# A field-interaction tower with 31 instead of 32 blocks of pairs a tile

## The chip, the core and the metric

One core of a Trainium2 chip runs the whole program. Five engines work at once, each through its own list of instructions, and wait for one another by semaphores: TensorE (PE, matrix products into PSUM), VectorE (DVE), ScalarE (ACT), GpSimd (POOL, which here only issues gathers) and SyncE (SP, which issues plain transfers). The metric is the time of one launch in microseconds (us); below it, the span from the first to the last instruction of one profiled execution.

## The reference

For each of 1024 samples 32 fields look up a row of 64 numbers in 32 tables. For each of the 496 pairs of fields i < j a 64x64 matrix K is applied, which gives one number a pair; these 496 numbers and 16 dense features go through three layers.

```python
e = jnp.stack([tbl_0[ids[:, 0]], ..., tbl_31[ids[:, 31]]], axis=1)     # 1024 x 32 x 64
z = jnp.einsum('bne,hne,bnh->bn', e[:, ROW_IDX], kernel, e[:, COL_IDX])  # 496 pairs
h = jnp.concatenate([z, dense_ctx], axis=1)
h = jnp.maximum(h @ W_top1 + b_top1, 0.0)                              # 512
h = jnp.maximum(h @ W_top2 + b_top2, 0.0)                              # 256
y = h @ W_top3
```

## The kernel before

The samples are worked on in 8 tiles of 128. In each tile the pairs are cut into 32 **blocks** of up to 16 pairs, two halves of 8 slots of 64 columns; `PLAN` sets their order. The fields stand turned in `emb_t`: entry m holds field 2m in partitions 0 to 63 and field 2m+1 in partitions 64 to 127, so the two halves of a block use different rows of TensorE and run side by side. A **straight** block (S, `block_u`, L517) holds a field's `emb_t` fixed and streams K past it, in pieces of up to 512 columns: a full block is one piece, a ragged one two (192 and 320 columns, or 64 and 448). A **turned** block (T, L510) holds K fixed, in eight pieces of 128 columns, and streams `emb_t`. Every fp32 product is issued as two passes, so a piece is two pairs of passes, one pass for either half in a pair.

What TensorE leaves in one of three PSUM slots (`u_ps`, `USLOTS`), VectorE multiplies with the lower fields (`multiply`, L421 and L434) and so empties the slot; TensorE may fill a slot again when the use three before is emptied (`slot_free`). Products of S blocks are added up by pair: the last four slots on VectorE (`sum_block`, L444), the others one by one on ScalarE (L342), in a ring of `SRING` = 5 buffers. Products of T blocks are added up on TensorE against `pick_sb` (L532, `pick_sums`, "picks" below) in four portions of four blocks a tile, from a ring of `TRING` buffers.

The three layers of a tile run in the next tile, at block numbers that are written out by hand (`LATE_SPREAD_AT` and on): spread and transposes after block 5, the first layer in two portions after blocks 9 and 13, the second after 18, the last with four picks after 23 (`SUMS_AT`), four picks after 27 (`LATE_SUMS_AT`). ScalarE copies between these steps, in its own list at the same block numbers, behind the sums of the blocks before: `copy_spread`, `hidden1` (L356), `hidden2` (L362), `copy_logit` (L370). All steps share one bank, `side_ps`, so the picks at `LATE_SUMS_AT` wait for `y_copied`, which `copy_logit` tells:

```python
def late_sums(t):
    if t > 0:
        pe.wait_ge(y_copied, t)
    pick_sums(t, PORTION, 2 * PORTION)
```

GpSimd gathers one field after the other (L299) into `emb`; those of tile t wait until a block of the tile before, or of their own, is filled (`GATHER_AT`, `OWN_GATHER_AT`). In tile 0 some wait until a slot is emptied (`FIRST_GATHERS`). Gathered fields are turned by TensorE (`turn_part`, L491) and copied to `emb_t` by VectorE (`copy_turned`, L408), in tile 0 in seven parts (fields 0 to 7, then four at a time) ahead of the blocks in `FIRST_TURN_AT`, later in three parts, the first of them a tile early at `EARLY_TURN_AT`. On VectorE the copy of a part stands just ahead of the multiply of the block that it is listed with.

Of the kernel before, what the change touches and what calls it, by code (L numbers as in the profile page):

```python
# [9 lines left out]
ALU = mybir.AluOpType  # L10
# [4 lines left out]
FIELDS = 32  # L15
EMBED = 64
# [10 lines left out]
SLOTS = 8  # L27
# [6 lines left out]
def full(m, c):  # L34
    return [(m, SLOTS * c, SLOTS, 0)]


def ragged(a):

    m, i = GROUP_PAIRS * a, SLOTS * a  # L40
    return [(m + 1, i, 3, 0), (m + 2, i, 5, 3)], [(m, i, 1, 0), (m + 3, i, 7, 1)]


def plan_blocks():

    order = ["SS", "TSSTSS", "TSTTSTSTSS", "TSTTSTSTSTSTTT"]
    blocks = []
    for a in range(GROUPS):
        x, y = ragged(a)
        fulls = [full(GROUP_PAIRS * a + d, c) for d in range(GROUP_PAIRS) for c in range(a)]  # L50
        group = [*fulls[:2 * a], x, *fulls[2 * a:], y]
        if a == GROUPS - 1:

            group = [*fulls[:2 * a], x, *fulls[2 * a:3 * a], y, *fulls[3 * a:]]
        blocks += zip(group, [kind == "T" for kind in order[a]], strict=True)
    assert all(len(b) == 1 and b[0][2] == SLOTS for b, turned in blocks if turned)
    return blocks
# [15 lines left out]

def part_of(parts, n):

    return next(p for p, (_, stop) in enumerate(parts) if max(m for m, _, _, _ in BLOCKS[n]) < stop)


LOW = SLOTS // 2
# [2 lines left out]
ON_DVE = 4  # L82
USLOTS = 3
SRING = 5
TRING = 11
EMBS = 3

GATHER_AT = [6, 6, 7, 8, 8, 9, 9, 10, 11, 11, 12, 14, 14, 15, 16, 16, 17, 18, 18, 19, 20, 20, 21, 24, 25, 28, 29]  # L90
OWN_GATHER_AT = [0, 1, 1, 2, 3]
FIRST_GATHERS = {16: ("turn", 0, 1), 18: ("u", 0, 2), 20: ("turn", 0, 2), 23: ("u", 0, 4), 24: ("u", 0, 5),
                 27: ("turn", 0, 3), 29: ("u", 0, 6), 31: ("u", 0, 7)}

assert len(GATHER_AT) + len(OWN_GATHER_AT) == FIELDS

# [13 lines left out]

def places(n):

    out = []
    for half in range(HALVES):
        for m, i0, w, at in BLOCKS[n]:
            out += [(half * SLOTS + at + d, i0 + d, 2 * m + half) for d in range(w) if i0 + d < 2 * m + half]
    return out
# [46 lines left out]

FIRST_TURN_AT = {0: 0, 2: 1, 4: 2, 6: 3, 10: 4, 16: 5, 21: 6}
EARLY_TURN_AT = 27
TURN_AT = {5: 1, 13: 2}


# [38 lines left out]
LOGIT = CHUNKS - 1  # L210

# [1 line left out]
def build(nc, ids, tables, k_pairs, dense, w1, b1, w2, b2, w3, ident, pick, out):  # L213
    with ExitStack() as ctx:
# [91 lines left out]
        @block.sync  # L306
        def _(sp):
            by_tile = ids.rearrange("(t p) f -> p t f", p=P)
            sp.dma_start(ids_sb[:, 0], by_tile[:, 0]).then_inc(first_ids_loaded, 16)
            sp.dma_start(id_sb[:], ident).then_inc(id_loaded, 16)  # L310
            sp.dma_start(ids_sb[:, 1:], by_tile[:, 1:]).then_inc(ids_loaded, 16)
            c = 0
            for p, stop in enumerate(K_WITH_PART):
                while c < stop:
                    if c == 1 or (c > 1 and c == K_WITH_PART[p - 1]):
                        first, last = FIRST_PARTS[p]
                        sp.wait_ge(first_gathered[p], 16 * 2 * (last - first))
# [83 lines left out]
        def _(dve):  # L401
# [9 lines left out]
            def multiply(t, n):  # L411
# [3 lines left out]
                if TURNED[n]:  # L415
                    at = t * NT + T_INDEX[n]
                    if at >= TRING:
                        dve.wait_ge(picked, at - TRING + 1)
                    (_, i0, _, _), = BLOCKS[n]
                    low = emb_t[t % 2][:, i0 // 2:i0 // 2 + LOW, :].rearrange("p k b -> p (k b)")  # L420
                    done = nc.vector.tensor_tensor(  # L421
                        prod_t[at % TRING][:].rearrange("p (h x) -> p h x", h=HALVES), u,
                        low.unsqueeze(1).to_broadcast([P, HALVES, BANK]), ALU.mult)
                else:
                    at = t * NS + S_INDEX[n]
                    if at >= SRING:
# [43 lines left out]
        def _(pe):  # L470
# [25 lines left out]
            def block_u(t, n):  # L496
# [203 lines left out]
```

## Time and profile before

| | us |
|---|---|
| median of 3 runs | 409.34 (408.49 to 409.52) |
| the profiled execution | 408.65 |
| its span | 406.8 |
| around the span | 1.85 |

In the rows below a start is in us from the span's start; "x" counts instructions, and an fp32 product counts twice, once for either pass. An instruction's own duration has its latency in it, so neighbours overlap; the chain of waits shows each stretch from one start to the next. Brackets in the timeline hold the idle time before an instruction and what ended it.

### The profile page before, as it was taken

Reading aid. Unit: us, or ns where it says so; the run is one execution under the profiler, and the core shown is the slowest. Engines: PE = TensorE matmul, PEld = TensorE weight load, DVE = VectorE, ACT = ScalarE, POOL = GpSimd, SP = SyncE. Lnnn points to the kernel's source line nnn. Section 1 sums busy time; section 2 is a strip of 40 time slices with the busy share of each in tenths; the row PEclk is TensorE's granted clock in tenths of the full one; section 3 lists DMA queues with packets and bytes.
Section 4 is the critical chain, followed back from the end, with each engine's and each line's share of the span. In section 5 each row is a group of like instructions: output and inputs, shape, how many; then the busy total and the mean of one; then the engine's idle time right before and its main releaser. Section 6 shows DMA issues by size and latency. Waiting matters only on the chain.

```text
span 406.8 us, 13543 instructions
## 1 busy us (share of the span) xinstructions
PE 377.4 (93%) x4528; PEld 275.3 (68%) x4528; DVE 360.1 (89%) x479; ACT 316.7 (78%) x2887; POOL 241.9 (59%) x260
## 2 busy tenths in 40 slices
PE   0477888999999999999999999999999999999997
PEld 0255566687766877687675877677776877678766
DVE  0259998999999999999999999999999999999981
ACT  1158875799859997699859997699959998599972
POOL 5777777777765776467745777457745777510000
PEclk9999999999999999999999999999999999999999
DMA  3576771111111111011101111011100111000000
GB/s 87 180 225 205 264 205 29 28 27 28 28 23 24 27 30 28 18 22 30 30 18 22 27 31 26 21 21 28 28 21 19 29 31 28 16 10 2 2 3 0
DMA packets 14565, 19.53 MB, mean 48 GB/s; under 512 B 7192, under 2 KB 7840, under 8 KB 14496
## 3 DMA queue, kind: packets, MB, share of 16 engines
q0 software_dynamic: 8192, 8.40, 9.5%
q1 hardware_dynamic: 6304, 10.27, 8.0%
q8 instruction: 36, 0.59, 0.6%
q14 instruction: 33, 0.27, 0.2%
HBM read 18.65 MB, written 0.00 MB: 46 GB/s over the span
## 4 chain that ended last, share of the span: by engine, by line
PE 85%; POOL 6%; issue 4%; DVE 3%; DMA 2%; ACT 0%; POOLq 0%
PE u_ps L510 29%; PE u_ps L517 26%; PE side_ps L532 14%; PE side_ps L566 7%; POOL emb L299 6%; PE side_ps L575 3%; PE u_ps L491 3%; DVE prod_t L421 2%; DMA emb<-tbl,ids_sb 2%; PE u_ps L593 1%; PE side_ps L585 1%; PE side_ps L558 1%; PE u_ps L607 0%; DMA ids_sb<-ids 0%; DVE emb_t L408 0%
## 5 line engine op out<-in xcount | busy, mean ns | idle before, releaser
L342 ACT ACTIVATE prod_s<-prod_s 128x64 f32<-128x64 f32 x1408 | 297.2, 403 | 79.6 <-DVE prod_s L434 78.8
L299 POOL DMA_INDIRECT emb<-tbl,ids_sb x256 | 241.7, 944 | 115.2 <-issue 55.2
L342 ACT ACTIVATION_READ_ACCUMULATOR prod_s<-prod_s 128x1 f32 x1408 | 279.7, 317 | 0.0
L434 DVE TENSOR_TENSOR prod_s<-u_ps,emb 128x640 f32<-128x640 f32 (+4 forms) x192 | 157.4, 861 | 14.8 <-PE u_ps L517 14.7
L421 DVE TENSOR_TENSOR prod_t<-u_ps,emb_t 128x1024 f32<-128x1024 f32 x128 | 154.9, 1216 | 6.4 <-PE u_ps L510 6.3
L510 PEld LDWEIGHTS u_ps<-emb_t,k_sb 64*128 64x128 f32 x2048 | 130.4, 190 | 44.2 <-issue 21.8
L510 PE MATMUL u_ps<-emb_t,k_sb 64*128 64x128 f32 x2048 | 137.9, 278 | 5.1 <-DVE prod_t L421 2.3
L517 PE MATMUL u_ps<-k_sb,emb_t 64*128 64x512 f32 (+4 forms) x768 | 139.7, 480 | 2.7 <-DVE emb_t L408 1.5
L517 PEld LDWEIGHTS u_ps<-k_sb,emb_t 64*128 64x128 f32 x768 | 60.5, 192 | 25.6 <-issue 13.0
L532 PE MATMUL side_ps<-prod_t,pick_sb 128*32 128x256 f32 x1024 | 63.3, 382 | 0.0
L444 DVE TENSOR_REDUCE h<-prod_s 128x4 f32<-128x256 f32 x128 | 52.4, 409 | 0.0
L532 PEld LDWEIGHTS side_ps<-prod_t,pick_sb 128*32 128x32 f32 x1024 | 32.0, 109 | 18.6 <-DVE prod_t L421 0.2
L408 DVE COPY emb_t<-u_ps 128x512 f32<-128x512 f32 (+2 forms) x28 | 21.4, 763 | 17.2 <-PE u_ps L491 16.2
L491 PE MATMUL u_ps<-id_sb,emb 64*128 64x64 f32 x256 | 14.5, 239 | 19.2 <-DMA emb<-tbl,ids_sb 19.0
L566 PEld LDWEIGHTS side_ps<-h_t,w_sb 128*128 128x128 f32 x224 | 26.1, 191 | 6.2 <-ACT h_t L351 5.3
L491 PEld LDWEIGHTS u_ps<-id_sb,emb 64*128 64x128 f32 x256 | 10.6, 143 | 28.4 <-issue 18.1
L566 PE MATMUL side_ps<-h_t,w_sb 128*128 128x128 f32 x224 | 28.7, 281 | 0.0
L575 PE MATMUL side_ps<-h_t,w_sb 128*128 128x128 f32 x112 | 14.4, 281 | 0.0
L575 PEld LDWEIGHTS side_ps<-h_t,w_sb 128*128 128x128 f32 x112 | 13.0, 191 | 0.8
L356 ACT ACTIVATE h_t<-side_ps,b_sb 128x128 f32<-128x128 f32 x28 | 8.4, 446 | 0.0
L351 ACT ACTIVATE h_t<-side_ps 128x512 f32<-128x512 f32 x7 | 6.7, 955 | 0.0
L362 ACT ACTIVATE h_t<-side_ps,b_sb 128x128 f32<-128x128 f32 x14 | 5.5, 537 | 0.0
(23 smaller groups left out, 33.4 us busy)
## 6 DMA issues: line engine op xcount, KB each, us to landing
k_sb<-k_pairs SPq DMA_DIRECT2D x16, 512.0 KB, 4.6
emb<-tbl,ids_sb POOLq DMA_INDIRECT x256, 2.4
w_sb<-w SPq DMA_DIRECT2D x1, 1024.0 KB
w_sb<-w SPq DMA_DIRECT2D x1, 512.0 KB
h<-dense SPq DMA_DIRECT2D x8, 8.0 KB
out<-y_row SPq DMA_DIRECT2D x8, 0.5 KB
ids_sb<-ids SPq DMA_DIRECT2D x1, 112.0 KB, 2.3
id_sb<-ident SPq DMA_DIRECT2D x1, 64.0 KB, 2.1
```

Source lines behind the costliest of these rows:

```text
L299: nc.gpsimd.indirect_dma_start(emb[t % EMBS][:, f * EMBED:(f + 1) * EMBED], None, tables[f], bass.IndirectOffsetOnAxis(ap=ids_sb[:, t, f:f ...
L342: done = nc.scalar.activation(slot, slot, ACT.Copy, accum_out=acc_ps[:, t % 2, column:column + 1])
L408: nc.vector.tensor_copy(emb_t[t % 2][:, first:last, :].rearrange("p m (h b) -> p m h b", h=HALVES), turned_half[:, :last - first]).then_in ...
L421: done = nc.vector.tensor_tensor(prod_t[at % TRING][:].rearrange("p (h x) -> p h x", h=HALVES), u, low.unsqueeze(1).to_broadcast([P, HALVE ...
L434: done = nc.vector.tensor_tensor(product[:, :, cols], u[:, :, cols], low.unsqueeze(1).to_broadcast([P, HALVES, w * EMBED]), ALU.mult)
L444: nc.vector.tensor_reduce(h0[t][:, column:column + ON_DVE], product[:, cols].rearrange("p (n e) -> p n e", e=EMBED), AX_X, ALU.add,).then_ ...
L491: done = nc.tensor.transpose(u[:, at:at + P // 2], emb[t % EMBS][rows, 2 * m * EMBED:(2 * m + 2) * EMBED], id_sb[rows, rows])
L510: done = nc.tensor.matmul(u[:, half * BANK + d * P:half * BANK + (d + 1) * P], k_sb[rows, n * BANK + d * P:n * BANK + (d + 1) * P], emb_t[ ...
L517: done = nc.tensor.matmul(u[:, half * BANK + s * EMBED:half * BANK + (s + w) * EMBED], emb_t[t % 2][rows, m], k_sb[rows, n * BANK + s * EM ...
L532: done = nc.tensor.matmul(side_ps[quad:quad + QUAD, :T_CHUNKS].rearrange("p c b -> p (c b)"), pick_sb[:, 30 - 2 * place:62 - 2 * place], p ...
L566: done = nc.tensor.matmul(side_ps[:, m], w1_sb[:, c, m * P:(m + 1) * P], h0_t[:, c], start=(c == 0), stop=(c == 3))
L575: done = nc.tensor.matmul(side_ps[:, m], w2_sb[:, c, m * P:(m + 1) * P], h1_t[:, c], start=(c == 0), stop=(c == 3))
```

## The change

The pairs are cut anew into 31 blocks a tile. The pairs of neighbours (2m, 2m+1), which the ragged blocks carried beside wasted slots, make one straight block, `DIAGONAL`, of sixteen pieces of 64 columns. The six other ragged blocks are full, in pieces of 128 and 384 or of 256 and 256 columns. 16 T blocks stay and 15 S blocks, 12 sums on ScalarE for each. The kinds stand mostly in twos. `TRING` grows from 11 to 13 and `EMBS` falls from 3 to 2. One gather waits on each block, and the hand-written numbers move.

```diff
-def ragged(a):
-
-    m, i = GROUP_PAIRS * a, SLOTS * a
-    return [(m + 1, i, 3, 0), (m + 2, i, 5, 3)], [(m, i, 1, 0), (m + 3, i, 7, 1)]
+def ragged(*pieces):
+
+    block, at = [], 0
+    for m in pieces:
+        first = m // GROUP_PAIRS * GROUP
+        block.append((m, first, 2 * m - first, at))
+        at += 2 * m - first
+    assert at == SLOTS
+    return block
...
+DIAGONAL = [(2 * s + half, s, half) for half in range(HALVES) for s in range(SLOTS)]
...
-    order = ["SS", "TSSTSS", "TSTTSTSTSS", "TSTTSTSTSTSTTT"]
...
+    blocks = [
+        ragged(1, 3), *fulls(4), *fulls(5), ragged(2, 6), *fulls(6), *fulls(7), ragged(5, 7),
+        *fulls(8), *fulls(9), *fulls(10), *fulls(11), ragged(9, 11),
+        *fulls(12), *fulls(13), *fulls(14)[:1], ragged(10, 14), *fulls(14)[1:],
+        *fulls(15)[:1], ragged(13, 15), DIAGONAL, *fulls(15)[1:]]
+    order = "STTSTTS" "STTSSTTSS" "STTSSTTSSTTSSTT"
...
-TRING = 11
-EMBS = 3
-
-
-
-GATHER_AT = [6, 6, 7, 8, 8, 9, 9, 10, 11, 11, 12, 14, 14, 15, 16, 16, 17, 18, 18, 19, 20, 20, 21, 24, 25, 28, 29]
-OWN_GATHER_AT = [0, 1, 1, 2, 3]
+TRING = 13
+EMBS = 2
+
+
+GATHER_AT = list(range(6, NB))
+OWN_GATHER_AT = list(range(FIELDS - len(GATHER_AT)))
 FIRST_GATHERS = {16: ("turn", 0, 1), 18: ("u", 0, 2), 20: ("turn", 0, 2), 23: ("u", 0, 4), 24: ("u", 0, 5),
-                 27: ("turn", 0, 3), 29: ("u", 0, 6), 31: ("u", 0, 7)}
+                 27: ("u", 0, 6), 29: ("turn", 0, 3), 31: ("u", 0, 7)}
...
-FIRST_TURN_AT = {0: 0, 2: 1, 4: 2, 6: 3, 10: 4, 16: 5, 21: 6}
-EARLY_TURN_AT = 27
+FIRST_TURN_AT = {0: 0, 1: 1, 3: 2, 7: 3, 11: 4, 16: 5, 21: 6}
+EARLY_TURN_AT = 26
 TURN_AT = {5: 1, 13: 2}
...
-LATE_SPREAD_AT, HIDDEN1_AT, LATE_HIDDEN1_AT, HIDDEN2_AT, SUMS_AT, LATE_SUMS_AT, SPREAD_AT = 5, 9, 13, 18, 23, 27, 31
-LAST_SPREAD_AT = 29
+LATE_SPREAD_AT, HIDDEN1_AT, LATE_HIDDEN1_AT, HIDDEN2_AT, SUMS_AT, LATE_SUMS_AT, SPREAD_AT = 5, 9, 13, 18, 23, 26, 30
+LAST_SPREAD_AT = 28
...
+                    if BLOCKS[n] is DIAGONAL:
+
+                        by_four = emb[t % EMBS][:].rearrange("p (s f e) -> p f s e", f=4, e=EMBED)
+                        done = nc.vector.tensor_tensor(
+                            product.rearrange("p h (s e) -> p h s e", e=EMBED),
+                            u.rearrange("p h (s e) -> p h s e", e=EMBED), by_four[:, 1:3], ALU.mult)
+                        done.then_inc(slot_emptied, 1)
+                        return
...
+                if BLOCKS[n] is DIAGONAL:
+                    for m, s, half in sorted(DIAGONAL):
+                        rows = slice(half * EMBED, (half + 1) * EMBED)
+                        done = nc.tensor.matmul(
+                            u[:, half * BANK + s * EMBED:half * BANK + (s + 1) * EMBED], emb_t[t % 2][rows, m],
+                            k_sb[rows, n * BANK + s * EMBED:n * BANK + (s + 1) * EMBED], start=True, stop=True)
+                    done.then_inc(slot_filled, 1)
+                    return
```

K is laid out on the host to match.

VectorE's list of the kernel before, tile 0, at the copy of part 3 (fields 16 to 19), which is listed with block 6; block 6 reads part 2 (`prod_s` and `prod_t` are rings of products):

```order
L421 TENSOR_TENSOR prod_t1<-u_ps2,emb_t0 128x1024
L444 TENSOR_REDUCE h0_0<-prod_s3 128x4
L408 COPY emb_t0<-u_ps0 128x256
L434 TENSOR_TENSOR prod_s4<-u_ps1,emb0 128x1024
L434 TENSOR_TENSOR prod_s0<-u_ps2,emb0 128x2x64
L434 TENSOR_TENSOR prod_s0<-u_ps2,emb0 128x2x448
L444 TENSOR_REDUCE h0_0<-prod_s4 128x4
```

VectorE's list of the changed kernel at the same part, which is listed with block 7; block 7 is made from part 3:

```order
L429 TENSOR_TENSOR prod_t3<-u_ps2,emb_t0 128x1024
L450 TENSOR_TENSOR prod_s2<-u_ps0,emb0 128x2x128
L450 TENSOR_TENSOR prod_s2<-u_ps0,emb0 128x2x384
L416 COPY emb_t0<-u_ps1 128x256
L450 TENSOR_TENSOR prod_s3<-u_ps2,emb0 128x1024
L460 TENSOR_REDUCE h0_0<-prod_s2 128x4
L429 TENSOR_TENSOR prod_t4<-u_ps0,emb_t0 128x1024
```

The multiply behind the copy is now of a block that is made from the part just copied; before it was of one that needed only earlier parts. Parts 4 and 5 (blocks 11 and 16) stand in the same way, where the kernel before first needed them at blocks 12 and 18.

ScalarE's list of the kernel before, tile 1, from the copies of the first layer (L356) to the copy of tile 0's result (L370):

```order
L356 ACTIVATE h_t<-side_ps,b_sb 128x128 x4
L342 ACTIVATE prod_s,acc_ps<-prod_s 128x64 x34
L362 ACTIVATE h_t<-side_ps,b_sb 128x128 x2
L342 ACTIVATE prod_s,acc_ps<-prod_s 128x64 x24
L370 ACTIVATE y_row<-side_ps 1x128
L342 ACTIVATE prod_s,acc_ps<-prod_s 128x64 x42
```

The same stretch of the changed kernel, where L364, L370 and L378 are these three copies:

```order
L364 ACTIVATE h_t<-side_ps,b_sb 128x128 x4
L350 ACTIVATE prod_s,acc_ps<-prod_s 128x64 x36
L370 ACTIVATE h_t<-side_ps,b_sb 128x128 x2
L350 ACTIVATE prod_s,acc_ps<-prod_s 128x64 x36
L378 ACTIVATE y_row<-side_ps 1x128
L350 ACTIVATE prod_s,acc_ps<-prod_s 128x64 x48
```

Between the copies of the first layer and that of the result stand 36 + 36 sums in place of 34 + 24, because three S blocks (14, 15, 16) come before the second layer's copies, and three (19, 20, 23) after.

## Rows read from the trace of the kernel before

**Rows 1.** The page: busy time of each engine, share of the span, instructions.
```profile
PE 377.4 (93%) x4528; PEld 275.3 (68%) x4528; DVE 360.1 (89%) x479; ACT 316.7 (78%) x2887; POOL 241.9 (59%) x260
```

**Rows 2.** Busy time by stretch: stretch, length, engines in page order, then granted clock.
```profile
14.00:31.00 17.00, 13.11 (x76) 8.68 (x76) 8.67 (x14) 7.01 (x67) 12.76 (x14) 1.00 0.74 242
36.00:57.00 21.00, 16.85 (x200) 12.15 (x204) 21.00 (x28) 18.01 (x173) 15.82 (x18) 1.00 0.74 229
...
195.00:242.00 47.00, 46.55 (x577) 34.33 (x577) 45.23 (x60) 39.84 (x370) 30.39 (x33) 1.00 0.12 24
```

**Rows 3.** Chain of waits through a tile: start, length, what.
```profile
199.28 0.89 PE u_ps L510 x16
200.18 0.86 PE u_ps L517 x4
...
203.79 0.64 PE u_ps L491 x16
...
214.24 1.23 DVE prod_t L421
...
227.00 0.86 PE u_ps L517 x8
...
232.93 1.84 PE u_ps L517 x12
...
250.33 0.65 PE u_ps L491 x16
```

**Rows 4.** Groups of instructions by shape: line, engine, count, busy us, mean ns, idle before.
```profile
L434 DVE TENSOR_TENSOR prod_s<-u_ps,emb 128x1024 f32<-128x1024 f32 x64 | 77.8, 1216 | 0.3 <-PE u_ps L517 0.2
...
L444 DVE TENSOR_REDUCE h<-prod_s 128x4 f32<-128x256 f32 x128 | 52.4, 409 | 0.0
...
L517 PE MATMUL u_ps<-k_sb,emb_t 64*128 64x64 f32 x128 | 11.4, 257 | 0.0
```

**Rows 5.** Timeline of ScalarE: first layer's copies, and the copy of a result.
```profile
232.04 0.69 ACT L356 ACTIVATE h_t<-side_ps,b_sb 128x128 f32<-128x128 f32 x2
...
246.20 0.29 ACT L370 ACTIVATE y_row<-side_ps 1x128 f32<-1x128 f32 x1
```

**Rows 6.** Timeline of TensorE: four places in tile 0, then picks after block 27 of tile 4.
```profile
21.88 2.08 PE L510 MATMUL u_ps<-emb_t,k_sb 64*128 64x128 f32 x16 [0.52 <-DVE emb_t L408]
23.75 1.92 PE L517 MATMUL u_ps<-k_sb,emb_t 64*128 64x512 f32 x4
...
61.12 1.93 PE L532 MATMUL side_ps<-prod_t,pick_sb 128*32 128x256 f32 x32
64.12 0.71 PE L491 MATMUL u_ps<-id_sb,emb 64*128 64x64 f32 x16 [1.07 <-DMA emb<-tbl,ids_sb]
...
248.40 1.94 PE L532 MATMUL side_ps<-prod_t,pick_sb 128*32 128x256 f32 x32
```

**Rows 7.** Busy time by stretch of ScalarE's sums alone (L342).
```profile
384.00:386.00 2.00, 2.00 (x20) 1.00 0.03 8
```

**Rows 8.** Timeline of VectorE in tile 0.
```profile
26.86 0.41 DVE L408 COPY emb_t<-u_ps 128x256 f32<-128x256 f32 x1
29.45 1.29 DVE L434 TENSOR_TENSOR prod_s<-u_ps,emb 128x384 f32<-128x384 f32 x2 [2.18 <-PE u_ps L517]
```

**Rows 9.** Timeline of GpSimd: a gather that waited, the last one of fields 0 to 15.
```profile
25.50 0.94 POOL L299 DMA_INDIRECT emb<-tbl,ids_sb  x1 [0.46 <-DVE prod_t L421]
...
61.72 0.94 POOL L299 DMA_INDIRECT emb<-tbl,ids_sb  x1 [0.30 <-issue]
```

**Rows 10.** Chain of waits at the end of the last tile.
```profile
392.03 1.86 PE side_ps L532 x32
393.90 1.99 PE u_ps L510 x32
395.88 1.43 PE side_ps L532 x24
397.31 0.37 PE acc_ps L558 x2
```

More of the change, by code:

```diff
@@ L35, in full, with fulls @@
     return [(m, SLOTS * c, SLOTS, 0)]
-def ragged(a):
-    m, i = GROUP_PAIRS * a, SLOTS * a
-    return [(m + 1, i, 3, 0), (m + 2, i, 5, 3)], [(m, i, 1, 0), (m + 3, i, 7, 1)]
-def plan_blocks():
-    order = ["SS", "TSSTSS", "TSTTSTSTSS", "TSTTSTSTSTSTTT"]
[L47 to L57, printed above, removed]
+def ragged(*pieces):
[7 more added lines that the diff above has]
+DIAGONAL = [(2 * s + half, s, half) for half in range(HALVES) for s in range(SLOTS)]
+def plan_blocks():
+    def fulls(m):
+        return [full(m, c) for c in range(m // GROUP_PAIRS)]
+    blocks = [
[4 more added lines that the diff above has]
+    order = "STTSTTS" "STTSSTTSS" "STTSSTTSSTTSSTT"
+    plan = list(zip(blocks, [kind == "T" for kind in order], strict=True))
+    assert all(len(b) == 1 and b[0][2] == SLOTS for b, turned in plan if turned)
+    return plan
 PLAN = plan_blocks()
@@ L74, in part_of @@
 def part_of(parts, n):
-    return next(p for p, (_, stop) in enumerate(parts) if max(m for m, _, _, _ in BLOCKS[n]) < stop)
+    return next(p for p, (_, stop) in enumerate(parts) if max(piece[0] for piece in BLOCKS[n]) < stop)
 LOW = SLOTS // 2
@@ L111, in places @@
 def places(n):
[L113 to L117, printed above, removed]
+    if BLOCKS[n] is DIAGONAL:
+        return [(half * SLOTS + s, 2 * m, 2 * m + 1) for m, s, half in DIAGONAL]
+    return [(half * SLOTS + at + d, i0 + d, 2 * m + half)
+            for half in range(HALVES) for m, i0, w, at in BLOCKS[n] for d in range(w)]
 def act_slots(n):
@@ L251, in build @@
         gathered = [[sem(f"gathered{b}_{p}") for p in range(len(PARTS))] for b in range(EMBS)]
-        k_loaded = [sem(f"k_loaded{c}") for c in range(NB // K_PER_LOAD)]
+        k_loaded = [sem(f"k_loaded{c}") for c in range(K_WITH_PART[-1])]
         issued = sem("issued")
@@ L317, in _ @@
                         sp.wait_ge(first_gathered[p], 16 * 2 * (last - first))
-                    cols = slice(c * K_PER_LOAD * BANK, (c + 1) * K_PER_LOAD * BANK)
+                    cols = slice(c * K_PER_LOAD * BANK, min((c + 1) * K_PER_LOAD, NB) * BANK)
                     sp.dma_start(k_sb[:, cols], k_pairs[:, cols]).then_inc(k_loaded[c], 16)
@@ L504, in block_u @@
                     pe.wait_ge(k_loaded[n // K_PER_LOAD], 16)
+                if BLOCKS[n] is DIAGONAL:
+                    for m, s, half in sorted(DIAGONAL):
[5 more added lines that the diff above has]
+                    return
                 for m, _, w, s in BLOCKS[n]:
@@ L661, in k_by_block @@
 def k_by_block(k):
-    order = np.full((HALVES, NB, SLOTS), PAIRS)
+    blocks = np.empty((HALVES, EMBED, NB, SLOTS, EMBED), k.dtype)
     for n in range(NB):
         for s, i, j in places(n):
-            order[s // SLOTS, n, s % SLOTS] = pair_row(i, j)
-    padded = np.concatenate([k, np.zeros((EMBED, 1, EMBED), k.dtype)], axis=1)
-    return np.concatenate([padded[:, order[half].reshape(-1)].reshape(EMBED, -1) for half in range(HALVES)])
+            pair = k[:, pair_row(i, j)]
+            swapped = BLOCKS[n] is DIAGONAL and s < SLOTS
+            blocks[s // SLOTS, :, n, s % SLOTS] = pair.T if swapped else pair
+    return blocks.reshape(HALVES * EMBED, NB * BANK)
 def kernel(**inputs):
```

## The prediction

> **What bounds the kernel now.** I read the page first: TensorE is busy 93% of the span and VectorE 89% [rows 1]. Shares over the whole span hide the stages, so next the busy time by stretch. In a steady stretch of 47 us TensorE is busy 46.55, VectorE 45.23, ScalarE 39.84, at a granted clock of 1.00, the 2.4 GHz level; between 36 and 57 us, in tile 0, VectorE is busy all 21.00 and TensorE 16.85 [rows 2]. So two engines are almost equally full: TensorE sets the pace of tiles 1 to 7, VectorE that of tile 0. Then the chain of waits: the transposes for the next tile start at 203.79 and again at 250.33, so a tile takes 46.54; between them the chain stays on TensorE but for one step of 1.23 over VectorE, at 214.24 [rows 3]. The first such transposes start at 64.12, after 1.07 of waiting for a gather [rows 6]. The span is thus 64.12, seven times 46.54, and an end of 16.9.
>
> **A tile, TensorE's own work.** From one start to the next a full S block takes 0.86, one of 192 and 320 columns 0.86, one T block 0.89; 1.84 for a full one and one of 64 and 448 leaves 0.98 for the latter [rows 3]. 512 columns in two pairs of passes at 0.86 make 0.84 ns a column and pass, so 448 columns cost 0.75 and the 64 beside them 0.23: 0.115 for a pair of passes that streams 0.054. A T block's eight pairs of 128 columns take 0.111 each. A pair does not go below some 0.11, however few columns it streams. The new neighbours' block is sixteen such pairs: 16 x 0.112 = 1.79. The trace has no such block. Its bounds are 0.86, the pace of columns, and 2.85, the busy time of the 64-column pieces over tile 0 and all (11.4 / 128 x 32) [rows 4]; transposes, which stream 64 columns too, would make it 1.28 (0.64 / 8 x 16, 203.79) [rows 3]. I take 1.79, from the nearest row. The Trainium skill (TensorE: Matmul & The Clock Gate, Step-by-step: what each phase is for) lets a weight load be pulled ahead while matmuls of other rows run. By that alone the block would cost 0.86; the 0.115 above speaks for a load that 64 columns don't cover.
>
> S blocks before: 8 x 0.86 + 4 x 0.86 + 4 x 0.98 = 14.24. After: 8 x 0.86, six of two pieces at 0.87 (128 columns at 0.112 a pair, 384 at 0.32), 1.79: 13.89. **-0.35** a tile: the block that goes is eaten up almost wholly by the sixteen small pieces. T blocks, picks, layers and turns stay; that kinds stand in twos saves nothing, since 0.89 and 0.86 hold in a change of kind too (199.28, 200.18) [rows 3].
>
> **VectorE.** It loses one multiply (1216 ns) and one sum (409) a tile [rows 4], and two second pieces at 0.07 (1.29 for 192 and 320 against 1.22) [rows 4, 8]: 1.75 of 45.2. The new multiply reads `emb` in strides; bounded by 1.22 and, at the worst, some 1 more a tile, it lies beside TensorE either way. TensorE's waits for VectorE are about 1 a tile (one of them at 214.24); the relief takes between none and all of it. I take **-0.35**, because the five blocks around that wait stay as heavy.
>
> **ScalarE and the late picks.** This is where I see a new wait. ScalarE's pace is 0.2 a sum (20 instructions, ten sums, in 2.00) [rows 7]. Before, it starts the first layer's copies at 232.04 and the result's at 246.20 [rows 5], with 58 sums between; TensorE wants that result gone at 248.40 [rows 6], 1.9 after its end. Now 72 sums stand there. Added up: 232.04, four copies 1.3 (0.69 for two), 72 x 0.2 = 14.4, two copies 0.5, the result's 0.29, a semaphore 0.1 to 0.2: 248.6. TensorE comes to these picks one T block (0.89) and one surplus (0.12) earlier, at 247.3. It waits 1.1 to 1.8, by how much of ScalarE's small gaps was counted; I take **+1.2**. Queued behind on TensorE are four picks, the next tile's sixteen transposes and all blocks after; VectorE waits for those, so nothing makes it good. A tile becomes 46.54 - 0.35 - 0.35 + 1.2 = 47.04, seven of them **+3.5**.
>
> **Tile 0.** Up to the copy of part 2 (26.86) [rows 8] both kernels wait for the same gathers, but the old one has four blocks behind it and the new one three. From there to the transposes for tile 1 both have 24 blocks (12 S, 12 T) and eight picks. What differs is where copies stand: parts 3, 4 and 5 are now copied directly ahead of the multiply of a block that is made from them. VectorE has then nothing to do until TensorE has run that block. Such a place is in the old trace: copy at 26.86, multiply at 29.45, 2.18 of idle time [rows 8]. TensorE ran at half pace there, 1.87 for a T block (21.88 to 23.75) [rows 6]; with 0.89 it is 1.2. Three times 1.2 = 3.6 in a stretch in which VectorE had no idle time [rows 2]. TensorE's arrival moves from 63.05 (64.12 - 1.07) to about 67.0 with 0.3 for a copy that starts later: **+2.9** over 64.12. Gathers give the lower bound: that of field 18 waited for the slot of block 2, by 25.50 [rows 9]; block 2 now starts behind another T block at 23.75 instead of 21.88 [rows 6], so it and all later ones go 1.87 later, the last for tile 1 at 63.6 in place of 61.72 [rows 9], +1.9 at 64.12. I keep 2.9; the upper bound is 5, if the bubbles delay TensorE's later blocks too.
>
> **End.** After the last late picks stood an S block and T, picks, two T; now two S (0.87 and 1.79), picks, two T: **+0.8**. ScalarE's last sums are covered: 27 starts at 0, its products are there at 2.4, 24 sums end at 7.3, the copy at 7.7; TensorE reaches its transposes at 0.97 + 1.89 + 1.86 + 1.99 + 1.43 = 8.1 [rows 10].
>
> **At nothing:** one gather a block (1.25 each on GpSimd, 0.94 and 0.30 idle [rows 9]; blocks come every 46.54 / 31 = 1.50, and part 0 has five blocks and eight picks until it is turned; a gather that came late would cost its lateness at the turn); two `emb` buffers (each gather waits for block 6 or later of the tile before, when the old contents are read); 256 KB less of K; a longer ring.
>
> **The sum.** 2.9 + 3.5 + 0.8 = 7.2 on the profiled execution's 408.65 (span 406.8 and 1.85 around it): 415.9. That execution lies 0.7 under the median of 409.34, so for a median I say 416.5.
>
> **Rivals.** (a) *The result is copied in time.* If ScalarE's sums start earlier by 1.2 or more than I added up, the wait is nothing, and 416.5 - 7 x 1.2 = 408.1, not slower. For it: VectorE delivers earlier. Against: ScalarE's list is full through that stretch, so earlier products only queue. The point is whether the copy ends before TensorE's arrival. (b) *The new block streams at the pace of columns*, its weight loads hidden behind the products of the other half: 1.79 - 0.86 = 0.93 less, eight times, 409.1. For it: at 512 columns nothing of a load is seen. Against it: the 0.115 of the 64-column pairs. (c) Both: 400.7. (d) *TensorE falls to half pace.* Before each of the three copies in tile 0 it stands idle 2 to 3.6 by my reckoning (it is three blocks ahead and has no slot). Early in the old trace, with waits between short bursts, a T block took 1.87 though the granted clock reads 1.00 [rows 2, 6]; each block so run costs 0.98 more, and three to five of them make 420. The Trainium skill (TensorE: Matmul & The Clock Gate, HAM oscillation — how this bites in real kernels) warns that pauses between bursts bring the lower clock back; no row here shows a fall after the first rise. (e) *Nothing is late in tile 0*: 413.6, inside my case.
>
> **Chances.** Forecast with (e) 0.58; (a) 0.15, half of it faster and half the same; (b) 0.12, mostly the same; (c) 0.06, faster; (d) 0.09. Faster by over 0.3% (1.2 us, about what a measurement can tell here): 0.15. Within: 0.14. Slower: 0.71. The likeliest case alone gives 413 to 419. The range reaches to (a) and (d): 408 to 421.
>
> **What would show it.** On the chain: TensorE at the picks after block 26 released by ScalarE's copy of the result, 1 to 2 a tile; if no such step is there, (a). The 64-column products of the new block: 1.8 from its start to the next block's; 0.9 would be (b). In tile 0 VectorE idle by 1.2 before three multiplies, the transposes for tile 1 at 66 to 67.5. A tile of 47.0 from transposes to transposes; below 46.5 my balance of the tile is wrong. Blocks at twice 0.89 between 35 and 60 us would be (d).

## The result

| | before | after |
|---|---|---|
| median | 409.08 (408.49 to 409.52, 8 runs) | 418.38 (417.43 to 420.22, 8 runs) |
| ratio | | 1.0237, 95% interval 1.0216 to 1.0257 |
| profiled execution | 408.65 | 419.82 |
| its span | 406.8 | 418.0 |
| transposes for tile 1 | 64.12 | 68.40 |
| a tile, from transposes to transposes | 46.54 | 47.40 |
| the end: span less tile 0 and seven such tiles | 16.9 | 17.8 |

The changed kernel is 2.4% slower; the forecast was 416.5, with 408 to 421 as its range. In the profiled executions the difference of the spans is tile 0's 4.28, seven tiles of 0.86 and 0.89 at the end: 11.2. That execution of after lies 1.4 over the median of its runs. In experiment 10 below, whose tiles and end are as long, tile 0 alone is 2.3 shorter, so it is tile 0 that differs between these two executions. If tiles and end are as long in every execution, which only the profiled ones show, tile 0 costs 9.3 - 6.9 = 2.4 over the medians, 9.3 apart.

### The profile after

The page: busy time of each engine, then the shares of the chain of waits by engine. Against [rows 1] TensorE has 128 more instructions and is busy a little less, VectorE lost 10 us, and ScalarE gained 4.

```profile
PE 376.5 (90%) x4656; PEld 285.2 (68%) x4656; DVE 350.3 (84%) x447; ACT 320.7 (77%) x2951; POOL 242.5 (58%) x260
...
PE 44%; ACT 36%; DVE 11%; issue 5%; POOL 3%; DMA 1%; DVEq 0%
```

The same shares on the page of before:

```profile
PE 85%; POOL 6%; issue 4%; DVE 3%; DMA 2%; ACT 0%; POOLq 0%
```

ScalarE's busy share even fell by a point, yet it went from 0% to 36% of the chain. Where it enters is seen on the chain through a tile (start, length, what):

```profile
201.27 6.20 ACT prod_s L350 x61
...
207.55 1.12 ACT prod_s L350 x5
208.66 0.03 ACT y_row L378
...
208.74 1.93 PE side_ps L556 x32
...
212.23 1.73 PE u_ps L524 x32
213.97 1.84 PE u_ps L534 x32
```

TensorE's late picks (L556) are released by ScalarE's copy of the result (L378), and that stands behind a long run of sums (L350). The view of waits says how often and how long (us in total, times, longest):

```profile
PE side_ps L556 <- ACT y_row L378: 8.5, 7, 1.2
```

8.5 us in seven waits, once in each of tiles 1 to 7. The same chain shows the neighbours' block (L524): 1.73 from its start to the next block's. Its multiply on VectorE, by shape (busy, mean ns, then idle before):

```profile
L442 DVE TENSOR_TENSOR prod_s<-u_ps,emb 128x1024 f32<-128x1024 f32 x8 | 9.8, 1225 | 2.1 <-PE u_ps L524 2.1
```

The strided read of `emb` costs next to nothing: 1225 ns against 1216 for a plain multiply [rows 4].

Tile 0 on VectorE (start, length, instruction, idle time before it and what ended it): the three multiplies that stand right behind the copy of their own fields (37.02, 43.89, 52.71), and the one other wait that the view shows between 36 and 57 us.

```profile
37.02 1.23 DVE L450 TENSOR_TENSOR prod_s<-u_ps,emb 128x1024 f32<-128x1024 f32 x1 [1.23 <-PE u_ps L541]
...
43.89 1.22 DVE L450 TENSOR_TENSOR prod_s<-u_ps,emb 128x1024 f32<-128x1024 f32 x1 [1.27 <-PE u_ps L541]
...
47.23 1.22 DVE L429 TENSOR_TENSOR prod_t<-u_ps,emb_t 128x1024 f32<-128x1024 f32 x1 [0.16 <-PE u_ps L534]
...
52.71 1.22 DVE L450 TENSOR_TENSOR prod_s<-u_ps,emb 128x1024 f32<-128x1024 f32 x1 [1.27 <-PE u_ps L541]
```

The same stretch on TensorE, with two rows from ahead of it:

```profile
27.34 2.08 PE L541 MATMUL u_ps<-k_sb,emb_t 64*128 64x256 f32 x8 [0.73 <-DVE emb_t L416]
29.21 3.62 PE L534 MATMUL u_ps<-emb_t,k_sb 64*128 64x128 f32 x32
...
35.84 1.13 PE L541 MATMUL u_ps<-k_sb,emb_t 64*128 64x512 f32 x4 [1.61 <-DVE emb_t L416]
36.80 1.95 PE L534 MATMUL u_ps<-emb_t,k_sb 64*128 64x128 f32 x32
38.59 1.03 PE L541 MATMUL u_ps<-k_sb,emb_t 64*128 64x512 f32 x4
...
42.72 1.13 PE L541 MATMUL u_ps<-k_sb,emb_t 64*128 64x512 f32 x4 [2.54 <-DVE emb_t L416]
43.65 3.54 PE L534 MATMUL u_ps<-emb_t,k_sb 64*128 64x128 f32 x32
46.92 2.07 PE L541 MATMUL u_ps<-k_sb,emb_t 64*128 64x512 f32 x12
...
68.40 0.71 PE L507 MATMUL u_ps<-id_sb,emb 64*128 64x64 f32 x16
```

And its granted clock there (stretch, length, engines in page order, then the clock):

```profile
36.00:57.00 21.00, 15.26 (x142) 10.67 (x142) 17.20 (x23) 17.16 (x165) 16.05 (x17) 0.92 0.63 189
```

Two T blocks take 1.79 from 36.80 and 3.27 from 43.65: there the clock was at its lower level, 1.2 GHz, which the mean of 0.92 in this row shows and [rows 2] did not. TensorE had idled 1.61 and 2.54 shortly before. While it ran slowly VectorE waited for it once, by 0.16 (47.23); nearly all of VectorE's idle time in this stretch lies in the three places above.

### The profile page after: what moved, and what is told of

Same layout as the page of the kernel before. It is cut to its first block, busy times and chain, and to the rows that moved or that the text cites. A ratio compares the mean times of both kernels' runs of the same rounds, so it can differ in the third digit from the quotient of the medians.

```text
span 418.0 us, 13815 instructions
## 1 busy us (share of the span) xinstructions
PE 376.5 (90%) x4656; PEld 285.2 (68%) x4656; DVE 350.3 (84%) x447; ACT 320.7 (77%) x2951; POOL 242.5 (58%) x260
## 4 chain that ended last, share of the span: by engine, by line
PE 44%; ACT 36%; DVE 11%; issue 5%; POOL 3%; DMA 1%; DVEq 0%
ACT prod_s L350 33%; PE u_ps L534 12%; PE side_ps L556 11%; PE u_ps L541 11%; DVE prod_s L450 6%; PE side_ps L590 3%; PE u_ps L524 3%; DVE prod_t L429 3%; POOL emb L307 3%; PE u_ps L507 2%; ACT h_t L364 2%; DVE h L460 1%; DMA emb<-tbl,ids_sb 1%; PE u_ps L617 1%; ACT h_t L370 1%
## 5 line engine op out<-in xcount | busy, mean ns | idle before, releaser
L350 ACT ACTIVATE prod_s<-prod_s 128x64 f32<-128x64 f32 x1440 | 301.2, 426 | 88.8 <-DVE prod_s L450 88.8
L350 ACT ACTIVATION_READ_ACCUMULATOR prod_s<-prod_s 128x1 f32 x1440 | 288.9, 340 | 0.0
L429 DVE TENSOR_TENSOR prod_t<-u_ps,emb_t 128x1024 f32<-128x1024 f32 x128 | 155.7, 1216 | 4.6 <-PE u_ps L534 4.5
L450 DVE TENSOR_TENSOR prod_s<-u_ps,emb 128x1024 f32<-128x1024 f32 (+3 forms) x160 | 137.2, 898 | 25.5 <-PE u_ps L541 24.8
L534 PEld LDWEIGHTS u_ps<-emb_t,k_sb 64*128 64x128 f32 x2048 | 130.3, 194 | 29.5 <-issue 16.9
L534 PE MATMUL u_ps<-emb_t,k_sb 64*128 64x128 f32 x2048 | 135.5, 281 | 4.0 <-DVE prod_t L429 2.1
L541 PE MATMUL u_ps<-k_sb,emb_t 64*128 64x512 f32 (+3 forms) x640 | 118.7, 490 | 8.4 <-DVE emb_t L416 8.1
L541 PEld LDWEIGHTS u_ps<-k_sb,emb_t 64*128 64x128 f32 x640 | 52.4, 193 | 34.7 <-issue 24.0
L556 PE MATMUL side_ps<-prod_t,pick_sb 128*32 128x256 f32 x1024 | 63.3, 382 | 8.6 <-ACT y_row L378 8.5
L556 PEld LDWEIGHTS side_ps<-prod_t,pick_sb 128*32 128x32 f32 x1024 | 32.0, 109 | 27.9 <-ACT y_row L378 9.8
L460 DVE TENSOR_REDUCE h<-prod_s 128x4 f32<-128x256 f32 x120 | 49.1, 409 | 0.0
L507 PE MATMUL u_ps<-id_sb,emb 64*128 64x64 f32 x256 | 14.4, 238 | 18.3 <-DMA emb<-tbl,ids_sb 17.8
L524 PEld LDWEIGHTS u_ps<-k_sb,emb_t 64*128 64x128 f32 x256 | 15.6, 188 | 2.1
L524 PE MATMUL u_ps<-k_sb,emb_t 64*128 64x64 f32 x256 | 15.2, 268 | 0.0
L442 DVE TENSOR_TENSOR prod_s<-u_ps,emb 128x1024 f32<-128x1024 f32 x8 | 9.8, 1225 | 2.1 <-PE u_ps L524 2.1
```

The lines of the kernel that those rows point to most:

```text
L350: done = nc.scalar.activation(slot, slot, ACT.Copy, accum_out=acc_ps[:, t % 2, column:column + 1])
L429: done = nc.vector.tensor_tensor(prod_t[at % TRING][:].rearrange("p (h x) -> p h x", h=HALVES), u, low.unsqueeze(1).to_broadcast([P, HALVE ...
L450: done = nc.vector.tensor_tensor(product[:, :, cols], u[:, :, cols], low.unsqueeze(1).to_broadcast([P, HALVES, w * EMBED]), ALU.mult)
L460: nc.vector.tensor_reduce(h0[t][:, column:column + ON_DVE], product[:, cols].rearrange("p (n e) -> p n e", e=EMBED), AX_X, ALU.add,).then_ ...
L507: done = nc.tensor.transpose(u[:, at:at + P // 2], emb[t % EMBS][rows, 2 * m * EMBED:(2 * m + 2) * EMBED], id_sb[rows, rows])
L524: done = nc.tensor.matmul(u[:, half * BANK + s * EMBED:half * BANK + (s + 1) * EMBED], emb_t[t % 2][rows, m], k_sb[rows, n * BANK + s * EM ...
```

## The experiments

### 1. The result's copy before a block's sums

```diff
+                    if t > 0 and n == SUMS_AT:
+                        copy_logit(t - 1)
                     if not TURNED[n]:
                         sum_block(t, n)
...
-                    if t > 0 and n == SUMS_AT:
-                        copy_logit(t - 1)
```

> The changed kernel, with ScalarE's copy of the result ahead of the twelve sums of block 23 instead of behind them; nothing else is moved. Theory A (the wait of TensorE at the late picks, seven times 1.2 us, is what makes tiles 1 to 7 slower): the wait goes, a tile takes 46.1 to 46.5 in place of 47.40, the time falls by 6 to 9 us, to 409 to 412. Theory B (the wait only takes up slack that VectorE's pace would take anyway): the late picks start at once, but TensorE then waits for VectorE's slots elsewhere, a tile stays at 47.2 to 47.4 and the time within 1.5 us of the changed kernel's 418.4.

Measured 410.99 us, ratio to before 1.004 (1.0028 to 1.0052): 7.4 less than the change as it was. TensorE's timeline of this kernel, the late picks and the transposes of two tiles:

```profile
160.93 0.71 PE L507 MATMUL u_ps<-id_sb,emb 64*128 64x64 f32 x16
161.48 1.09 PE L541 MATMUL u_ps<-k_sb,emb_t 64*128 64x128 f32 x8
...
205.18 1.93 PE L556 MATMUL side_ps<-prod_t,pick_sb 128*32 128x256 f32 x32
207.04 0.71 PE L507 MATMUL u_ps<-id_sb,emb 64*128 64x64 f32 x16
```

The late picks at 205.18 have no idle time before them, and a tile takes 46.12 (46.11 between these two rows, 46.12 between most others). One reordered copy is worth 1.28 a tile; theory A held and VectorE did not take the time back. Without this wait the changed tile is 0.42 shorter than the old one.

### 2. The copies of tile 0 earlier

```diff
-FIRST_TURN_AT = {0: 0, 1: 1, 3: 2, 7: 3, 11: 4, 16: 5, 21: 6}
+FIRST_TURN_AT = {0: 0, 1: 1, 3: 2, 6: 3, 10: 4, 14: 5, 19: 6}
```

> The changed kernel, with the copies of parts 3 to 6 of tile 0 listed with blocks 6, 10, 14 and 19 in place of 7, 11, 16 and 21, so that no copy stands directly ahead of the multiply of a block that is made from it. Theory A (VectorE's three idle places of 1.2 us make tile 0 slower, and the granted clock of 0.5 at 43.8 to 47.2 us follows from TensorE's idle time around them): the places go, the clock stays at 1.00 there, the transposes for tile 1 start at 65 to 66.5 in place of 68.40, the time falls by 2 to 3.5 us, to 415 to 416.5. Rival (the gathers for tile 1, or the fields of tile 0, come too late anyway): the idle places move to waits for gathers, the transposes start at 67.5 or later and the time stays within 1 us.

Measured 417.87 us, ratio 1.022 (1.0196 to 1.0244): 0.5 under the changed kernel, and its four runs overlap with that kernel's, so no gain is shown by the times. In the profile the mechanism is plain; TensorE at tile 1's transposes, then the clock's row:

```profile
65.98 0.71 PE L507 MATMUL u_ps<-id_sb,emb 64*128 64x64 f32 x16 [3.21 <-DMA emb<-tbl,ids_sb]
```

```profile
36.00:57.00 21.00, 16.88 (x182) 11.36 (x182) 20.86 (x29) 19.70 (x196) 16.04 (x17) 1.00 0.63 179
```

VectorE is busy again for all but 0.14 of the 21 us, the clock stays at 2.4 GHz, and TensorE arrives at 62.77, 5.6 earlier. 3.21 of that goes into a wait for the last gather. So theory A held for the idle places, the clock and the transposes (65.98 for 65 to 66.5), and the rival for the time. Against the profile of after tile 0 is 2.4 shorter; below 65.98 the gathers bind. That is the lower bound of the prediction, 64.12 + 1.9, to 0.04.

### 3. The neighbours' block in two wide pieces

```diff
-                    for m, s, half in sorted(DIAGONAL):
+                    for half in range(HALVES):
...
-                            u[:, half * BANK + s * EMBED:half * BANK + (s + 1) * EMBED], emb_t[t % 2][rows, m],
-                            k_sb[rows, n * BANK + s * EMBED:n * BANK + (s + 1) * EMBED], start=True, stop=True)
+                        done = nc.tensor.matmul(u[:, half * BANK:(half + 1) * BANK], emb_t[t % 2][rows, 15],
+                                                k_sb[rows, n * BANK:(n + 1) * BANK], start=True, stop=True)
```

> The changed kernel, with the sixteen pieces of 64 columns of the neighbours' block replaced by two pieces of 512 columns that hold one entry of emb_t fixed; the sixteen pair products of that block are then not those of the reference. Theory A (the block costs 1.73 us of TensorE on the path, because a pair of short products takes some 0.11 whatever it streams): the block takes 0.86, a tile 46.5 in place of 47.40, eight blocks give 7 us, 411 to 412. Rival (the block lies in a stretch in which TensorE waits for VectorE or ScalarE anyway): the time stays within 1.5 us of 418.4, with waits of 0.9 more elsewhere in the tile.

Measured 413.89 us, ratio 1.0123 (1.0094 to 1.0153): 4.5 less than the changed kernel. TensorE's timeline of this kernel:

```profile
160.91 0.71 PE L507 MATMUL u_ps<-id_sb,emb 64*128 64x64 f32 x16
...
162.38 1.02 PE L524 MATMUL u_ps<-k_sb,emb_t 64*128 64x512 f32 x4
163.24 2.15 PE L533 MATMUL u_ps<-emb_t,k_sb 64*128 64x128 f32 x32
165.32 1.93 PE L555 MATMUL side_ps<-prod_t,pick_sb 128*32 128x256 f32 x32
...
207.56 0.71 PE L507 MATMUL u_ps<-id_sb,emb 64*128 64x64 f32 x16
```

The block takes 0.86 (162.38 to 163.24) and a tile 46.65, 0.75 less than 47.40. The other 0.12 goes into the two T blocks behind it, which take 2.08 here (163.24 to 165.32) and 1.93 in experiment 1. The sixteen short pieces are thus on the path nearly in full: theory A held for the block, and its rival fell. The time that theory A gave, 411 to 412, was not reached. Seven tiles give 7 x 0.75 = 5.2 and the end 0.2; the 0.9 between that and the 4.5 of the medians is within the interval above, some 1.2 us to either side.

### 4. Both moves

Experiments 1 and 2 in one kernel.

> The changed kernel with both moves: the result's copy ahead of block 23's sums, and the copies of parts 3 to 6 of tile 0 one or two blocks earlier. If the two losses are separate, the gains add: 8 to 12 us, 406.5 to 410.5, about the kernel before or just below it. If both only uncover one bound (VectorE), the gain is that of the first move alone, 409 to 412.

Measured 408.89 us, ratio 1.0004 (0.9984 to 1.0023): no different from the kernel before. The gains add: 7.4 by the first move and 2.1 more by the second. The interval lies clear of experiment 1's, so on top of the first move the second one's gain is shown, which by itself (0.5) it was not. What is late at tile 1 is a gather again, and GpSimd's timeline names the place, the gather of field 18:

```profile
27.33 0.94 POOL L307 DMA_INDIRECT emb<-tbl,ids_sb  x1 [2.23 <-DVE prod_t L429]
```

All later gathers go 1.25 apart. In the profile of after this gather starts at 27.22, where [rows 9] have it at 25.50.

### 5 and 6. The gathers of tile 0 earlier

Experiment 5 adds the first of these lines to experiment 4, experiment 6 the second in its place:

```diff
-FIRST_GATHERS = {16: ("turn", 0, 1), 18: ("u", 0, 2), 20: ("turn", 0, 2), 23: ("u", 0, 4), 24: ("u", 0, 5),
+FIRST_GATHERS = {16: ("turn", 0, 1), 18: ("u", 0, 1), 20: ("turn", 0, 2), 23: ("u", 0, 4), 24: ("u", 0, 5),
...
+FIRST_GATHERS = {16: ("turn", 0, 1), 18: ("u", 0, 1), 20: ("turn", 0, 2), 23: ("u", 0, 3), 24: ("u", 0, 4),
```

> Both moves of the run before (result's copy first, copies of tile 0 earlier), and the gather of field 18 waits until block 1's slot is emptied instead of block 2's. In the run before, TensorE waited 2.96 us at 66.11 for the last gather of tile 1, and GpSimd stood idle 2.23 us before field 18's gather and never again up to there. Theory A (the gathers' stream sets the end of tile 0): all later gathers go about 1.9 us earlier, the transposes for tile 1 start at 64.0 to 64.6, the time falls by 1.5 to 2 us to 407, under the kernel before by 0.4 to 0.5%. Rival (a transfer of K or TensorE itself is next): the wait for the gather goes down, but the transposes stay at 65.5 or later and the time stays within 0.5 us.

Measured 407.55 us, ratio 0.9961 (0.9938 to 0.9984). The gain of 1.3 is smaller than theory A's: field 18's gather went at 25.59, but the next conditions, of fields 23 and 24, then came late, as GpSimd's timeline shows:

```profile
32.40 0.94 POOL L307 DMA_INDIRECT emb<-tbl,ids_sb  x1 [0.88 <-DVE prod_t L429]
```

Field 24's, next, waited 0.51. Tile 1's transposes start at 65.01, between what theory A (64.0 to 64.6) and its rival (65.5 or later) gave. So these two gathers were moved too.

> The version with both moves and field 18's gather earlier, and the gathers of fields 23 and 24 wait one block less too (blocks 3 and 4 in place of 4 and 5); in the run before, GpSimd stood idle 0.88 and 0.51 us there, 0.3 of each being its usual gap. Theory A (GpSimd's stream of gathers still sets the end of tile 0): the last gather for tile 1 goes at 61.8 in place of 62.57, the transposes start at 64.2 in place of 65.01, the time falls by 0.8 us to 406.8. Rival (a gather's landing beside K's transfers is what is late): the transposes stay at 64.8 or later, the time within 0.3 us of 407.55.

Measured 406.93 us, ratio 0.995 (0.9934 to 0.9965): faster than the kernel before by 0.5%, and the lowest median here, though its interval overlaps that of experiment 5. Tile 1's transposes, on TensorE's timeline of this kernel:

```profile
64.31 0.71 PE L507 MATMUL u_ps<-id_sb,emb 64*128 64x64 f32 x16 [1.32 <-DMA emb<-tbl,ids_sb]
```

They start at 64.31 for 64.2 expected: GpSimd's stream of 1.25 a gather sets the end of tile 0.

### 7. The picks behind block 5 one block earlier

In the kernel of experiment 5:

```diff
-LATE_SPREAD_AT, HIDDEN1_AT, LATE_HIDDEN1_AT, HIDDEN2_AT, SUMS_AT, LATE_SUMS_AT, SPREAD_AT = 5, 9, 13, 18, 23, 26, 30
+LATE_SPREAD_AT, HIDDEN1_AT, LATE_HIDDEN1_AT, HIDDEN2_AT, SUMS_AT, LATE_SUMS_AT, SPREAD_AT = 4, 9, 13, 18, 23, 26, 30
```

> As the kernel with both moves and field 18's gather earlier, and the four picks that end a tile (with the spread and its transposes) stand after block 4 in place of block 5. With the result's copy first, the T blocks 4 and 5 took 1.46 and 1.09 us of TensorE in a steady tile in place of 0.89: they wait for VectorE's slots, and picks ahead of the second of them would give VectorE time. Theory A (these waits are all that VectorE costs there): 0.4 to 0.7 us a tile, 3 to 5 us in all, 402 to 404. Rival (VectorE is short of time over the whole tile, the wait moves to the next run of blocks): within 1 us of the kernel without this move.

Measured 410.2 us, ratio 1.0031 (1.0005 to 1.0057): 2.65 slower than without it. TensorE's timeline:

```profile
173.41 1.09 PE L541 MATMUL u_ps<-k_sb,emb_t 64*128 64x128 f32 x8
175.31 1.13 PE L541 MATMUL u_ps<-k_sb,emb_t 64*128 64x512 f32 x4 [0.80 <-DVE emb_t L416]
```

Block 4 (168.85 to 169.94) no longer waits, but the S block from 173.41 takes 1.90, and the wait ends with VectorE's copy of a turned part: block 5, the turn and two S blocks now stand without picks between. A tile takes 46.49, 0.37 more. Theory A fell, and so did the rival's bound of 1 us: the wait moves, as the rival had it, but it also grows. That this is because the picks no longer give VectorE time for the copy is read from this place and not tested by itself.

### 8 and 9. What VectorE costs TensorE, before and after

The same cut in the kernel before and in that of experiment 1:

```diff
-                                        product[:, cols].rearrange("p (n e) -> p n e", e=EMBED), AX_X, ALU.add,
+                                        product[:, cols].rearrange("p (n e) -> p n e", e=EMBED)[:, :, :2], AX_X, ALU.add,
```

> The kernel before, with VectorE's sums over 2 of the 64 columns of a product only, so the last four slots' numbers of each S block are not those of the reference. It takes some 0.3 us of VectorE for each of 16 sums a tile, 5 us of 45. What falls is what TensorE waits for VectorE in a tile of the kernel before. Theory A (about 1 us a tile, as the prediction had it): a tile takes 45.4 to 45.7 in place of 46.54. Rival (0.3 us, the waits that the view by releasers shows): 46.2 to 46.3.

> The changed kernel with the result's copy first, and VectorE's sums over 2 of the 64 columns only (the last four slots' numbers of each S block are not those of the reference). Beside the kernel before with the same cut it tells the two small terms apart. Theory A (the prediction's: S blocks 0.35 less, TensorE's waits for VectorE 0.35 less): the tile falls from 46.12 by 0.35 less than that of the kernel before does, and both kernels then differ by 0.35. Rival (VectorE's relief gives nothing, the whole 0.42 that this kernel has over the one before is TensorE's own work): both fall by the same, and the difference stays 0.42. Second rival (all of it is relief): they come out equal.

One execution each: 404.77 and 409.74 us. A sum takes 0.15 in place of 0.41. The transposes, first of the kernel before with short sums:

```profile
155.92 0.71 PE L491 MATMUL u_ps<-id_sb,emb 64*128 64x64 f32 x16
201.94 0.71 PE L491 MATMUL u_ps<-id_sb,emb 64*128 64x64 f32 x16
```

and of the changed one with the result first:

```profile
160.98 0.71 PE L507 MATMUL u_ps<-id_sb,emb 64*128 64x64 f32 x16
206.84 0.71 PE L507 MATMUL u_ps<-id_sb,emb 64*128 64x64 f32 x16
```

A tile of the kernel before takes 46.02, one of the other 45.86. The first falls by 0.52, between theory A's 1 and the rival's 0.3; the second by 0.26. The difference that VectorE makes is thus 0.26, and the two kernels still differ by 0.16, of which the small waits that remain in both may be a part. Theory A of the second run (0.35) did not hold, nor did either rival (0.42, none).

Where the 0.16 comes from is seen by adding up, in these two tiles, from each block's start to the start of what follows. The S blocks, the neighbours' block included, take 15.33 before and 14.87 after, 0.46 less. The sixteen T blocks take 15.38 and 15.68, 0.30 more. All else on TensorE is as long in both. With full sums, in the kernel before and experiment 1, the T blocks differ by the same 0.30.

The second one's total is spoilt by tile 1, which takes 49.14: as its stretch after the wait for gathers shows, the granted clock fell there.

```profile
66.00:78.00 12.00, 12.00 (x142) 10.11 (x144) 6.78 (x10) 5.14 (x48) 7.87 (x9) 0.72 0.14 26
```

In tile 0, where its copies stand as late as in the changed kernel, the clock stayed up. The row of 36 to 57 us, and VectorE's second and third multiply behind such a copy:

```profile
36.00:57.00 21.00, 15.20 (x161) 10.14 (x158) 18.38 (x29) 18.50 (x178) 16.03 (x17) 1.00 0.65 193
```

```profile
41.36 1.23 DVE L450 TENSOR_TENSOR prod_s<-u_ps,emb 128x1024 f32<-128x1024 f32 x1 [1.27 <-PE u_ps L541]
...
48.98 1.22 DVE L450 TENSOR_TENSOR prod_s<-u_ps,emb 128x1024 f32<-128x1024 f32 x1 [1.27 <-PE u_ps L541]
```

### 10. The old places of the gathers

The changed kernel with the two lists of the kernel before:

```diff
-GATHER_AT = list(range(6, NB))
-OWN_GATHER_AT = list(range(FIELDS - len(GATHER_AT)))
+GATHER_AT = [6, 6, 7, 8, 8, 9, 9, 10, 11, 11, 12, 14, 14, 15, 16, 16, 17, 18, 18, 19, 20, 20, 21, 24, 25, 28, 29]
+OWN_GATHER_AT = [0, 1, 1, 2, 3]
```

> The changed kernel with the gathers of tiles 1 to 7 let go at the block numbers of the kernel before (up to two a block, from block 6 to 29, the last five at blocks 0 to 3). Theory A (one gather a block costs nothing, as the prediction had it): no wait of TensorE for a gather appears or goes, a tile stays at 47.40, the time within 0.3% of 418.4. Rival (gathers beside the multiplies cost VectorE or the transposes something): a tile differs by 0.2 us or more, the time by 1.4 or more.

Measured 419.44 us, ratio 1.0249 (1.0232 to 1.0267), whose interval overlaps the changed kernel's. Tile 0 and the transposes, on its timeline of TensorE:

```profile
27.11 1.13 PE L541 MATMUL u_ps<-k_sb,emb_t 64*128 64x256 f32 x8 [0.65 <-DVE emb_t L416]
28.08 1.95 PE L534 MATMUL u_ps<-emb_t,k_sb 64*128 64x128 f32 x32
...
33.76 1.13 PE L541 MATMUL u_ps<-k_sb,emb_t 64*128 64x512 f32 x4 [0.53 <-DVE emb_t L416]
...
41.57 3.32 PE L534 MATMUL u_ps<-emb_t,k_sb 64*128 64x128 f32 x32
44.62 2.29 PE L541 MATMUL u_ps<-k_sb,emb_t 64*128 64x512 f32 x12
...
66.12 0.71 PE L507 MATMUL u_ps<-id_sb,emb 64*128 64x64 f32 x16
...
113.51 0.71 PE L507 MATMUL u_ps<-id_sb,emb 64*128 64x64 f32 x16
160.89 0.71 PE L507 MATMUL u_ps<-id_sb,emb 64*128 64x64 f32 x16
```

A tile takes 47.38 (113.51 to 160.89); theory A held, and one gather a block costs and brings nothing.

## Why the prediction was right, step by step

| term (us) | predicted | shown |
|---|---|---|
| S blocks, a tile | -0.35 | -0.46 |
| T blocks, a tile | 0 | +0.30 |
| VectorE's relief, a tile | -0.35 | -0.26 |
| late picks wait for ScalarE, a tile | +1.2 | +1.28 |
| a tile | +0.5 | +0.86 |
| tile 0 | +2.9 | +4.28 in the profile, about +2.4 by the medians |
| end | +0.8 | +0.89 |

**The late picks** carried the sign and were sized right, and by the right count: 72 sums between two copies on ScalarE instead of 58. The wait reads 1.21 (8.5 over seven); moving the copy past twelve sums gave 1.28 a tile. Rival (a), the result in time, is excluded.

**The neighbours' block** took 1.73 for 1.79 predicted, 0.108 a pair of passes. Rivals (b) and (c) are excluded: at the pace of columns it is 0.86, as experiment 3 shows, and the tile would be shorter by 0.75. The Trainium skill (TensorE: Matmul & The Clock Gate, Step-by-step: what each phase is for), by which a weight load is pulled ahead while matmuls of other rows run, does not price this block; the measured 1.73 decides. The prediction's sentence that a pair does not go below some 0.11 is too wide: the transposes, 64 columns a piece as well, take 0.07 a pair (0.55 for sixteen instructions, 160.93 to 161.48 in experiment 1). That it is the weight load that sets the 0.11 is argued from the equal price of 64 and 128 columns; no run here isolates it.

**TensorE's other blocks** gave 0.16 a tile instead of 0.35. The S blocks are not what fell short. Behind transposes, picks or layers many of them take 0.05 to 0.1 more than the prices of the sum, but before and after alike, and the difference came out at 0.46 (experiments 8 and 9). The step that failed is that the T blocks stay as they were, since 0.89 holds in a change of kind [rows 3]: in their new places they take 0.30 more a tile. What makes them longer there was not tested. **The relief** was 0.26 for 0.35, and its upper bound was wrong: TensorE's waits for VectorE, put at about 1 a tile, gave only 0.52 to a cut of 4 us in VectorE's work. Both errors have one sign, and seven tiles carry them: (0.19 + 0.09) x 7 = 2.0 of the excess.

**Tile 0**: three idle places of 1.23 to 1.27 on VectorE, predicted 1.2 each; the last gather for tile 1 at 63.50 (predicted 63.6):

```profile
63.50 0.94 POOL L307 DMA_INDIRECT emb<-tbl,ids_sb  x1 [0.30 <-issue]
```

Rival (d) came true beside it in its sign and not in its price: the clock fell for some 3 us in the profile of after, and VectorE, which sets the pace there, waited 0.16 more. The idle places do not hang on the clock either: in experiment 9, where it stayed up, and in experiment 10, where it fell (T blocks at 41.57 took 3.05), they are 1.23, 1.27 and 1.27 as in the profile of after. Only where the fall meets such a place does it cost as much as (d) reckoned: in experiments 1 and 3 places grew to 2.1 to 2.2.

What sets the two profiles of late copies apart, 66.12 in experiment 10 and 68.40 in the profile of after, comes earlier. The S block at 27.34 in the latter takes 1.87 to the next block's start, at 29.21, which is half pace; the one at 27.11 in experiment 10 takes 0.97, although the granted clock reads 1.00 in both. At the S block of 35.84 and 33.76 the gap is 2.08 of the 2.28. The kernel before ran at half pace there too (1.86 from 27.33), so the 4.28 compares like with like. The prediction has no term for a change of this early pace, and no run sets it.

**The end** was 0.89 for 0.8: two S blocks, one of them of 1.73, behind the last late picks.

**At nothing** was right for the gathers of tiles 1 to 7 (experiment 10) and for the strided read, and wrong for the T blocks.

## What to carry over

A share of busy time does not show where an engine's list has slack: before, ScalarE was on nobody's path at 78%, and fourteen more sums ahead of one small copy put it on the chain of every tile. Where an engine in order serves both bulk work and a short answer that another engine waits for, count the bulk instructions between request and answer before and after the change, and put the answer first. Pieces that share a block's work are priced by their number once they are short: sixteen of 64 columns cost twice one row of 512, so filling wasted slots that way gives most of the saving back.

## What the runs showed of the hardware

- A pair of fp32 passes of 64 columns with its own weights takes 0.108 (1.73 / 16), as much as one of 128 columns in a T block (0.89 / 8 = 0.111); a pair of transposes of 64 columns takes 0.07. It goes with TensorE's clock: in experiment 9, at the lower level, the same block took 3.31.

```profile
67.94 3.52 PE L524 MATMUL u_ps<-k_sb,emb_t 64*128 64x64 f32 x32
71.25 3.23 PE L534 MATMUL u_ps<-emb_t,k_sb 64*128 64x128 f32 x32
```

- The granted clock came down again after waits between short bursts. With the late copies it did so in tile 0 in the profiles of after and of experiments 1, 3 and 10. In experiment 9, with the same late copies, it did not; there it came down behind 66 us, after a wait of 2.03 for a gather. With the earlier copies (experiments 2, 4, 5, 6 and 7) it stayed at 1.00 between 36 and 57 us, and a wait of 3.21 for a gather in experiment 2 was followed by no slower tile. Idle time alone does not tell when it falls. The Trainium skill (TensorE: Matmul & The Clock Gate, HAM oscillation — how this bites in real kernels) warns of pauses between bursts; four of the five profiles with late copies bear it out, and the wait of 3.21 shows a pause that cost nothing.
